# Score maxima right behind the q, k, v pieces in a two-layer transformer pipeline

## The diff under test

The rounds of the second half are split. TensorE first runs the q, k, v pieces of R (seven in layer 0, six in layer 1), then the nine pieces of the first MLP product of O. A chunk of raw scores follows given pieces: in layer 1 the first eight pieces, in layer 0 the pieces 0, 1, 3 and 6 (0, 1, 3 and 5 where R is already in layer 1). The transpose of the maxima follows piece 8 (piece 7 in the last case), and ScalarE negates and sends the maxima at the same place. ScalarE's and VectorE's programs follow the new order; in layer 1 VectorE now takes all sixteen maxima, and then the sums and the twelve linked operations, with no maxima between these.

```diff
--- before.py
+++ after.py
@@ -71,6 +71,18 @@
     return 4 if layer_of(u) == 0 else 8
 
 
+def n_front(u):
+
+    return 0 if not is_unit(u) else 7 if layer_of(u) == 0 else 6
+
+
+def max_after(u, front):
+
+    if layer_of(u) == 1:
+        return tuple(range(8)), 8
+    return ((0, 1, 3, 6), 8) if front == 7 else ((0, 1, 3, 5), 7)
+
+
 def proj_rows():
 
     rows = [(3, 0, 0, 0, 4, 0, DH), (3, 72, 1, 0, 3, 0, DH), (3, 126, 1, 3, 1, 0, 2),
@@ -723,27 +735,32 @@
                     order_q(X, 1)
                 if is_unit(O):
                     act.preload_act_table_set(GELU_SETS[layer_of(O)])
-                for k in range(1, 10):
-                    if k == 1 and is_unit(S):
-                        o_copy(S, 3)
-                    if is_unit(O):
-                        gelu(O, k - 1)
-                        if k in (4, 7):
-                            g_high(O, k // 3 - 1)
-                    if is_unit(R):
-                        if layer_of(R) == 0:
-                            if k in (2, 4, 5):
-                                qk_high(R, (2, 4, 5).index(k))
+                if is_unit(S):
+                    o_copy(S, 3)
+                front = n_front(R)
+                pieces = front + (NM if is_unit(O) else 0)
+                turn = min(max_after(X, front)[1], pieces - 1) if is_unit(X) else -1
+                for i in range(pieces):
+                    if i >= front:
+                        m = i - front
+                        gelu(O, m)
+                        if m in (3, 6):
+                            g_high(O, m // 3 - 1)
+                    elif layer_of(R) == 0:
+                        if i in (1, 3, 4):
+                            qk_high(R, (1, 3, 4).index(i))
+                        elif i >= 5:
+                            values_out(R, i - 5)
+                    else:
+                        if i < 4:
+                            row_out(R, i)
                         else:
-                            if k <= 4:
-                                row_out(R, k - 1)
-                            if k in (3, 5):
-                                squares(R, (k - 3) // 2)
-                        if k in (5, 6):
-                            values_out(R, k - 5)
-                if is_unit(X):
-                    negate_max(X)
-                    max_rows(X)
+                            values_out(R, i - 4)
+                        if i in (2, 4):
+                            squares(R, i // 2 - 1)
+                    if i == turn:
+                        negate_max(X)
+                        max_rows(X)
                 if is_unit(O):
                     g_high(O, 2)
                 if G == 7:
...
@@ -993,25 +1005,19 @@
                 if is_unit(X) and layer_of(X) == 0:
                     order_k(X, 0)
                     order_k(X, 1)
-                for k in range(8):
-                    front = is_unit(R)
-                    if front and layer_of(R) == 1 and k in (4, 6):
-                        head_sums(R, (k - 4) // 2)
-                    late = is_unit(X) and layer_of(X) == 1 and k == 7
-                    if front and layer_of(R) == 1 and k == 7:
-                        rsqrt_heads(R, [14, 15] if late else [])
-                    elif late:
-                        maxima(X, 14)
-                        maxima(X, 15)
-                    if is_unit(X):
-                        if layer_of(X) == 1 and k < 7:
-                            maxima(X, 2 * k)
-                            maxima(X, 2 * k + 1)
-                        elif layer_of(X) == 0 and k % 2 == 1:
-                            maxima(X, k - 1)
-                            maxima(X, k)
-                    if front and layer_of(R) == 0 and k in (2, 4, 5):
-                        qk_low(R, (2, 4, 5).index(k))
+                if is_unit(X) and layer_of(X) == 1:
+                    for e in range(16):
+                        maxima(X, e)
+                for k in range(4):
+                    if is_unit(X) and layer_of(X) == 0:
+                        maxima(X, 2 * k)
+                        maxima(X, 2 * k + 1)
+                    if is_unit(R) and layer_of(R) == 0 and k < 3:
+                        qk_low(R, k)
+                if is_unit(R) and layer_of(R) == 1:
+                    head_sums(R, 0)
+                    head_sums(R, 1)
+                    rsqrt_heads(R)
                 if n == -2:
                     blocks_rest(wproj_raw, wproj, 2, D)
                     conditions(0, 1)
@@ -1392,38 +1398,38 @@
                 down(7)
                 if is_unit(S):
                     prob_v(S, 2)
-                for k in range(9):
-                    if k == 0 and is_unit(S):
-                        prob_v(S, 3)
-                    if is_unit(R):
-                        if k == 0:
-                            pe.wait_ge(rem_done, q_of(R, 0) + 1)
-                            pe.wait_ge(lo_done, q_of(R, 0) + 1)
-                            if R % NB == 0:
-                                pe.wait_ge(wq_lo, 2 * (layer_of(R) + 1))
-                                pe.wait_ge(wr_done, 2 if R == 0 else 7)
-                            if is_unit(S):
-                                pe.wait_ge(exp_done, n_half(S + 1))
-                            elif R > 0:
-                                pe.wait_ge(qkl_done, 3 * R)
-                        if k < 4:
-                            if layer_of(R) == 0:
-                                qk_block(R, k)
-                                if k == 3:
-                                    qk_block(R, 4)
-                            else:
-                                qk_rows(R, k)
-                        elif k < 6:
-                            values(R, k - 4)
-                    if is_unit(X):
-                        if layer_of(X) == 1 and k < 8:
-                            max_scores(X, k)
-                        elif layer_of(X) == 0 and k < 8 and k % 2 == 1:
-                            max_scores(X, k // 2)
-                    if is_unit(O):
-                        fc1(O, k)
-                if is_unit(X):
-                    transpose_max(X)
+                if is_unit(S):
+                    prob_v(S, 3)
+                front = n_front(R)
+                pieces = front + (NM if is_unit(O) else 0)
+                chunks, turn = max_after(X, front) if is_unit(X) else ((), -1)
+                if is_unit(R):
+                    pe.wait_ge(rem_done, q_of(R, 0) + 1)
+                    pe.wait_ge(lo_done, q_of(R, 0) + 1)
+                    if R % NB == 0:
+                        pe.wait_ge(wq_lo, 2 * (layer_of(R) + 1))
+                        pe.wait_ge(wr_done, 2 if R == 0 else 7)
+                    if is_unit(S):
+                        pe.wait_ge(exp_done, n_half(S + 1))
+                    elif R > 0:
+                        pe.wait_ge(qkl_done, 3 * R)
+                for i in range(pieces):
+                    if i >= front:
+                        fc1(O, i - front)
+                    elif layer_of(R) == 0:
+                        if i < 5:
+                            qk_block(R, i)
+                        else:
+                            values(R, i - 5)
+                    else:
+                        if i < 4:
+                            qk_rows(R, i)
+                        else:
+                            values(R, i - 4)
+                    if i in chunks:
+                        max_scores(X, chunks.index(i))
+                    if is_unit(X) and i == min(turn, pieces - 1):
+                        transpose_max(X)
                 if n == -2:
                     condition(0, 1)
                 if n == -1:
```

More of the change, by code:

```diff
@@ L866, in head_sums, with rsqrt_heads @@
                                   AX.X, ALU.add).then_inc(ss_done, 1)
-            def rsqrt_heads(u, between):
+            def rsqrt_heads(u):
                 m = u - NB
@@ L875, in link @@
                     ins.then_inc(rs_chain, 1)
-                    if chain[0] % 4 == 0 and between:
-                        maxima(X_of[0], between.pop(0))
                     dve.wait_ge(rs_chain, 12 * m + chain[0])
@@ L889, in rsqrt_heads @@
                                                   op0=ALU.add, op1=ALU.mult))
-            X_of = [None]
             def maxima(u, e):
@@ L955, in step @@
                 R, X, S, O, G = n + 2, n + 1, n, n - 1, n - 2
-                X_of[0] = X
                 late_heads = is_unit(X) and layer_of(X) == 1
```

## The program it belongs to

```python
# layer 0
x = x + gate_msa * attention(modulate(layernorm(x), shift_msa, scale_msa))
x = x + gate_mlp * (gelu(modulate(layernorm(x), shift_mlp, scale_mlp) @ fc1_w + fc1_b) @ fc2_w + fc2_b)
# layer 1
q, k = rmsnorm(q, qg, HEAD_DIM), rmsnorm(k, kg, HEAD_DIM)
attn = softmax(einsum('bhqd,bhkd->bhqk', q * HEAD_DIM ** -0.5, k))
x = x + gate_msa * (einsum('bhqk,bhkd->bhqd', attn, v) @ proj_w.T + proj_b)
x = x + gate_mlp * (gelu_tanh(modulate(rmsnorm(x, g2, D), scale_mlp, shift_mlp) @ fc1_w.T + fc1_b) @ fc2_w.T + fc2_b)
```

## Baseline

| what | value |
|---|---|
| three runs | 894.26, 891.6, 891.8 us; median 891.8 |
| profiled execution | 893.15 us, span of the trace 890.9 us |
| mean granted clock of TensorE | 0.877 |
| TensorE busy | 715.8 us, 80% |
| VectorE busy | 445.9 us, 50% |
| ScalarE busy | 414.3 us, 46% |
| GpSimd busy | 286.2 us, 32% |
| chain that ended last | TensorE 61%, VectorE 14%, DMA 3% |

### Its profile

One profiled execution on the slowest core, in us unless ns is written; L12 is line 12 of the kernel. 1 busy time (PEld: TensorE's weight loads), 2 busy tenths in 40 slices (PEclk: granted clock), 3 DMA queues, 4 the chain that ended last, 5 costly groups with the idle time before them and its releaser, 6 DMA issues.

```text
span 890.9 us, 14885 instructions
## 1 busy us (share of the span) xinstructions
PE 715.8 (80%) x5592; PEld 599.7 (67%) x5592; DVE 445.9 (50%) x950; ACT 414.3 (46%) x799; POOL 286.2 (32%) x299
## 2 busy tenths in 40 slices
PE   3768677888898888588796778398998979797967
PEld 2638365878787877577675657377776767676767
DVE  4242355364645454466753556357466565745240
ACT  1212354454545454545363464363654645464622
POOL 4112023232323234433231342542424234322343
PEclk9956576899989999799998798699897979899999
DMA  6356533333343343504122341040212213030100
GB/s 178 86 119 196 111 77 71 80 83 80 82 103 65 100 79 91 124 5 118 23 81 72 103 132 40 12 110 14 80 56 72 63 36 87 1 104 18 42 16 18
DMA packets 110602, 67.47 MB, mean 76 GB/s; under 512 B 41594, under 2 KB 108394, under 8 KB 110532
## 3 DMA queue, kind: packets, MB, share of 16 engines
q1 hardware_dynamic: 109764, 66.27, 29.0%
q10 hardware_dynamic: 768, 0.26, 0.1%
HBM read 30.27 MB, written 7.11 MB: 42 GB/s over the span
## 4 chain that ended last, share of the span: by engine, by line
PE 61%; DVE 14%; SPq 6%; issue 6%; ACT 5%; POOL 4%; DMA 3%; ACTq 1%; POOLq 0%; DVEq 0%
PE ps L1331 11%; PE ps L1313 10%; PE ps L1144 10%; PE ps L1164 4%; DVE mx L904 4%; PE ps L1296 3%; PE ps L1093 3%; PE ps L1266 3%; PE ps L1227 3%; PE ps L1112 2%; PE ps L1219 2%; DVE rt L885 2%; SPq L333 2%; PE ps L1258 2%; DMA stack<-nm 2%
## 5 line engine op out<-in xcount | busy, mean ns | idle before, releaser
L1313 PE MATMUL ps<-hs,w 128*128 128x256 f32 (+1 forms) x1008 | 153.6, 300 | 13.1 <-issue 12.7
L462 POOL TENSOR_TENSOR g_lo<-g_y,g_hi 128x768 fp32r<-128x768 f32 x48 | 87.8, 1830 | 224.9 <-ACT g_hi L641 224.9
L1313 PEld LDWEIGHTS ps<-hs,w 128*128 128x128 f32 (+1 forms) x1008 | 132.3, 197 | 25.9 <-issue 15.1
L1331 PE MATMUL ps<-w,g_hi 128*128 128x288 f32 x576 | 136.0, 321 | 0.1
L617 ACT ACTIVATE prob<-ps 128x512 f32<-128x512 f32 x192 | 104.1, 596 | 58.6 <-PE ps L1258 33.0
L636 ACT ACTIVATE g_y<-ps 128x256 f32<-128x256 f32 x144 | 55.4, 384 | 157.8 <-PE ps L1313 154.2
L904 DVE TENSOR_REDUCE mx<-ps 128x2 f32<-128x512 f32 x128 | 83.2, 690 | 48.6 <-PE ps L1227 48.6
L1331 PEld LDWEIGHTS ps<-w,g_hi 128*128 128x128 f32 x576 | 102.5, 206 | 4.7 <-POOL g_lo L462 0.3
L1331 PE MATMUL ps<-w,g_lo 128*128 128x288 f32 x288 | 92.2, 320 | 0.0
L1144 PE MATMUL ps<-wqkv,hs 128*128 128x288 f32 (+1 forms) x448 | 73.3, 306 | 6.9 <-DVE wqkv L774 6.9
L565 ACT ACTIVATE y<-ps,mod 128x256 f32<-128x256 f32 (+1 forms) x96 | 46.9, 564 | 56.2 <-PE ps L1112 56.2
(11 more groups left out here) (132 smaller groups left out, 1193.7 us busy)
## 6 DMA issues: line engine op xcount, KB each, us to landing
stack<-qk_h SPq DMA_DIRECT2D x128, 126.0 KB
stack<-qk_l SPq DMA_DIRECT2D x64, 126.0 KB
w_raw<-in_w SPq DMA_DIRECT2D x6, 576.0 KB, 5.7
w_raw<-in_w SPq DMA_DIRECT2D x6, 432.0 KB, 4.8
xp<-in_x SPq DMA_DIRECT2D x16, 144.0 KB, 3.2
ada_w<-in_ada_w SPq DMA_DIRECT2D x8, 288.0 KB
stack<-qk_h SPq DMA_DIRECT2D x128, 18.0 KB
v_scratch<-qk_row SPq DMA_DIRECT2D x16, 144.0 KB, 2.7
```

What stands on the lines that cost most here:

```text
L462: pool.tensor_tensor(g_lo[:, 3 * j:3 * j + 3, :], g_y[:, (u + j) % 2, :, :], g_hi[:, 3 * j:3 * j + 3, :].bitcast(F32), ALU.subtract).then_ ...
L1313: ins = pe.matmul(ps[:, (W0, W1)[m % 2], 0:TOK], w1[0:rows, b, m * P:(m + 1) * P], hs[0:rows, 1, a, :], start=(n == 0), stop=(n == len(PAS ...
L1331: ins = pe.matmul(ps[:, (W0, W1)[t], 0:D], g[:, m, t * P:(t + 1) * P], w2[:, w, m, :], start=False, stop=(n == 26))
```

## Timing with the edit

The edit cost 5.7% of the run time.

The changed kernel takes 948.16 us (median of 4 runs, 936.24 to 954.36) against 892.73 us: slower, ratio 1.0568, 95% interval 1.0502 to 1.0634. The profiled execution took 936.24 us, its span 934.0 us, 43.1 us more than before.

The account below looks back on a forecast made before the run. The prediction took the kernel as a pipeline of steps (about 43 and 51 us) with TensorE busy but waiting at the seam between steps. Sum: 891.8 - 14 (layer 0) + 8 (layer 1) = 886 us, range 875 to 899.

Parts of the forecast that it names:

- 14 us gained in layer 0: Seam between layer 0 steps: an earlier transpose ends TensorE's wait, gaining 2 to 2.5 us in each of six or seven steps.
- 8 us lost in layer 1: Layer 1 seam: heads' transposes come later, 9 us lost, less about 1 us in the step preparing fresh weights.
- the time at which the seventh MLP product ends in layer 1: Layer 1, second half: eight chunks of some 1.88 us come first, so this product ends near 670.8.
- the DMA of the negated maxima: Layer 0 seam: TensorE waited for it 14.2 us in seven steps; now it lands long before the seam.
- the lost overlap: Layer 0: products no longer overlapping, with VectorE's reordering of k met sooner, cost about 1 us per step.
- the strongest way to the other side: Layer 0's first chunks wait for reordered k, lowering the clock; no gain there, layer 1's loss stays: 901 us; slower 0.29.
- GpSimd's later second low half: Layer 1: low half and scaling end near 677, 1.4 us later, in about six steps: 9 us lost.

## Looking back

### Why the prediction was wrong

The prediction was 886 us, faster: 14 us gained in layer 0, 8 us lost in layer 1. Measured were 948.16 us against 892.73.

**The main cause is a buffer that the prediction never looked at.** In layer 1 ScalarE squares q and k of the first and then of the second 128 tokens into one buffer, and VectorE must have summed the first squares before the second are written. Before, VectorE did this after the first eight maxima. In the changed order it takes all sixteen maxima first, and ScalarE, whose program has fixed order, stood still for up to 8.6 us, 63.6 us in eight waits, with the evictions and GELUs behind it; TensorE then waited for the GELUs to free the banks that its MLP products are written to (33.9 us in 19 waits). A second buffer for the squares, and nothing else, took the ratio to the kernel before from 1.0568 to 1.0267, about 27 us (28.7 us between the profiled spans), and the plain layer 1 steps (those that prepare no weights) from 56.3 to 57.1 us to 51.9 to 52.8 us. Summing after the tenth maximum, with one buffer, gave back nearly as much: 916.51 us, ratio 1.0307. VectorE's late sums alone, put into the old kernel, cost 33.7 us (923.46 against 889.74 us), with the same wait at 57.4 us; there they put back the inverse root as well.

The step that failed is the time at which the seventh MLP product ends in layer 1, on which the rest of the estimate hung. The prediction counted TensorE's and VectorE's work, eight chunks at 1.88 us, took ScalarE to be free, and put this end at 670.8, which is 20.9 us into the second half of the step. In the plain steps of the changed kernel it came 25.4 to 26.1 us into it, and with the second buffer 21.0 us. So the count was right for what it counted, and ScalarE's wait was missing from it.

**The gain in layer 0 was mis-sized, and went the other way.** The prediction said that the DMA of the negated maxima would no longer hold up the seam between two steps. That was right: the waits of layer 0's scores for it fell from 14.2 us in seven to 3.6 us in one. It also said that the first chunk, now right behind the first q, k piece, would meet the reordering of k and that this and the lost overlap would cost about 1 us a step. The wait ahead of that chunk alone was 2.0 us, and in some executions TensorE ran at the lower clock behind it, as it had behind the seam before. With the changed order in the first nine steps alone, two such steps took 43.7 and 43.8 us at a mean granted clock of 0.92, the first five steps of layer 0 222.1 us against 214.1 us, and the kernel 907.50 us against 889.74 us, 18 us more (ratio 1.0182). With the chunks of raw scores later, the first behind the third piece, and VectorE's first low half ahead of the first maxima, it took 882.47 us (0.9902): the wait was 0.33 us, the clock full, the step 40.4 us. So a gain was there to be had, about 9 us net, but the place of the chunks, with VectorE's order to match, turned it into a loss of 18 us.

The second to fifth layer 0 steps of all profiled executions show what is wait and what is clock. At a like granted clock the new order is longer by 0.2 to 0.5 us on the mean: 43.8 against 43.6 us at 0.92, 42.5 against 42.1 us at 0.96, 41.6 us (one step) against 41.0 us at 1.00. With the chunks later the step is 0.6 us shorter than in the old order at 1.00. The same step at 0.92 instead of 1.00 takes over 2 us more. So the wait ahead of the first chunk, net of the one that it replaced at the seam, cost little by itself, and most of what these steps lost, and of what they could gain, is the clock. How much that is differs between executions: in the profiled one of the changed kernel one step had a wait of 1.99 us and kept the full clock, and the first five steps took only 215.7 us. What decides it no run here shows.

The prediction's sentence on the strongest way to the other side had named this cause in layer 0, and gave 901 us if layer 0 gained nothing. Two parts were missing from it: layer 0 lost up to 18 us where it should have gained nothing, and the buffer cost 27 us.

**The loss in layer 1 by GpSimd's later second low half was right in kind and near in size.** The prediction said that GpSimd forms the low half of the second three MLP pieces later, scales q and k behind it, and so puts the heads' transposes 1.4 us later. With the second buffer they came 27.7 us into the second half instead of 25.7 us, and the plain steps were 0.8 to 2.0 us longer than before; the changed order in the layer 1 steps alone, with two buffers, cost 9.0 us (900.72 against 891.72 us, ratio 1.0118), where 8 us had been forecast. Part of that is luck: VectorE's chain of the inverse root, which the prediction left out of its sum, ended within 0.1 us of GpSimd's low half, because two of its operations (one in the kernel before) took 1.8 us instead of 0.2 us beside GpSimd's.

By these ratios the parts are 3.0 points for the buffer, 1.8 for layer 0 and 1.2 for the rest of layer 1, together 6.0 points where the whole change measured 5.7: they come near to accounting for it, within the intervals. The kernel with the changed order in the first nine steps alone still had one wait for the buffer, 4.4 us at the change of layers, so that a little is counted twice.

### What to carry to other kernels

When operations are moved in one engine's program, list for every buffer that they read who writes it next, and what stands behind that writer in its own order: here a sum moved back by eight maxima held the writer, and all that follows the writer. Moving work to the front of a stage also moves it toward the producers of its inputs; look at when they end, and put one or two independent pieces in between. A wait of 2 us ahead of TensorE can cost more than 2 us: with the same program a layer 0 step with that wait took 41.6 us at a mean granted clock of 1.00 and 43.7 us at 0.92. So compare the granted clock of a stretch and not only its gaps.

### What the runs showed of the hardware

In the changed kernel with a second buffer for the squares, an operation of VectorE on a 128x64 tile, which takes 0.23 us, took 1.77 us when it started 0.15 us after GpSimd's low half of 1.84 us, and ended 0.08 us after it. The same happened 3 us later with the next low half (1.77 us, started 0.12 us behind it). The Trainium skill, SBUF — State Buffer, section "SBUF: two separate sides", says that the two engines share a pair of ports by a lock held for a whole instruction; these rows agree. The chain on VectorE is so lengthened by 1.5 us for each of the two long operations that GpSimd starts within it.

The wait ahead of the first chunk in layer 0 has the same look. In the changed kernel the first reordering of k began at 279.83 on VectorE, within a GpSimd operation of 1.50 us that began at 279.43, and took 1.64 us; the second took 0.68 us. By these two figures some 1 us of the 2.0 us wait is GpSimd's, an estimate; no run moved that operation.

Executions of one kernel differ by the clock: the profiled one of the changed kernel took 936.24 us at a mean granted clock of 0.873, another 948.09 us at 0.857. With the chunks of layer 0 later eight executions lay between 879.74 and 886.41 us at 0.886 to 0.899.
